# Products of zeros on TensorE: ten instead of seven at the start, and some more in the pauses of the last layer

### What is the reference?

```python
x = _layernorm(x + _L0_gnn_ref(...), axis=-1)   # 8-head attention under the graph's mask, and a feed-forward
x = _layernorm(x + _L1_gnn_ref(...), axis=-1)   # four relations: masks @ x, times a weight each
x = _layernorm(x + _L2_gnn_ref(...), axis=-1)   # graph attention, one head
x = _layernorm(x + _L3_gnn_ref(...), axis=-1)   # graph attention, four heads of 32:

h = (node_feats @ W.T + b).reshape(Bb, Nn, Hh, Cc)
logits = leaky_relu(l_src[:, :, None, :] + l_dst[:, None, :, :], ALPHA)
logits = where(adj_matrix[..., None] == 1, logits, NEG_INF)
probs = softmax(logits, axis=2)
out = einsum('bijh,bjhc->bihc', probs, h)
```

### What does the change do?

Ten products of zeros, in place of seven, stand in front of the first product. For the second graph's steps of layer 3 (`h3`, `targets3`, `turn` of layer 3, `sum3`, `pv3T`) the number of zeros in a planned pause is worked out anew: from the later of PE's planned end and the bank's planned release, up to 0.25 us before the next step's planned start, at 0.215 us each, rounded up, with no least length of the pause. This puts products of zeros into 11 pauses. The order of all other steps is the same.

```diff
-WARMING = 7
+WARMING = 10
 HELD = 3
 PARTS = 3 * HALVES
 WARM_GAP, WARM_SHARE, WARM_COST = 0.8, 0.5, 0.215
+END_ROOM = 0.25
+END_STAGES = "h3", "targets3", "turn", "sum3", "pv3T"
...
             gap = start[step] - free_at
             fill = int(gap * WARM_SHARE / WARM_COST)
-            if fill and gap > WARM_GAP and not turned and free_at > 0:
+            ending = b == BATCH - 1 and stage in END_STAGES and (stage != "turn" or n[0] == 3)
+            if ending:
+                bank_free = end["evac", turned[-2][1], turned[-2]] + HOP
+                fill = math.ceil((start[step] - max(free_at, bank_free) - END_ROOM) / WARM_COST)
+                if fill > 0:
+                    order.append((TENSOR, "warm", 0, (len(turned), fill)))
+            elif fill and gap > WARM_GAP and not turned and free_at > 0:
                 order.append((TENSOR, "first_warm", 0, fill))
             elif fill and gap > WARM_GAP and len(turned) >= 2 and end["evac", turned[-2][1], turned[-2]] + HOP < free_at:
                 order.append((TENSOR, "warm", 0, (len(turned), fill)))
```

More of the change, by code:

```diff
@@ L7 @@
+import math
 from contextlib import ExitStack
```

### Where does the old version spend its time?

The page is one execution under the profiler, slowest core; times in us unless marked ns, Lnnn a source line. Parts: engine busy times, 40 slices in busy tenths (PEclk is TensorE's granted clock), DMA queues, the critical chain, the costliest instruction groups (busy, mean ns, idle before and its releaser), DMA issues.

```text
span 199.3 us, 5243 instructions; the slowest of 8 cores (198.6 to 199.3 us)
## 1 busy us (share of the span) xinstructions
PE 177.4 (89%) x1787; PEld 130.4 (65%) x1787; DVE 170.0 (85%) x534; ACT 154.6 (78%) x321; POOL 47.2 (24%) x72
## 2 busy tenths in 40 slices
PE   6999999999999999999999998699998979367760
PEld 1546665777778888756697896464976858245530
DVE  0188999999898999995577999999998989999984
ACT  2159899989898988853565984079999999999950
POOL 7910099500201212130040143420020032000031
PEclk9999999999999999999999999999999999999995
DMA  4999812489500000000000000000000000000002
GB/s 115 188 172 177 236 53 89 101 141 213 180 2 3 0 3 0 5 2 3 0 2 3 0 0 5 0 0 3 2 0 5 0 3 0 0 26 7 0 3 79
DMA packets 7002, 9.07 MB, mean 46 GB/s; under 512 B 704, under 2 KB 5952, under 8 KB 6976
## 3 DMA queue, kind: packets, MB, share of 16 engines
q1 hardware_dynamic: 4352, 5.71, 11.7%
q0 software_dynamic: 2336, 2.63, 8.6%
q10 hardware_dynamic: 288, 0.39, 0.6%
HBM read 9.52 MB, written 1.31 MB: 54 GB/s over the span
## 4 chain that ended last, share of the span: by engine, by line
PE 63%; DVE 15%; issue 10%; ACT 8%; DMA 2%; POOL 1%; POOLq 0%; DVEq 0%; ACTq 0%
PE tr_ps L866 17%; PE work_ps L1002 10%; PE acc_ps L879 8%; PE work_ps L982 5%; PE scores_ps L911 4%; DVE masked L1340 4%; PE work_ps L971 3%; PE scores_ps L919 3%; DVE probsT L1346 2%; PE work_ps L834 2%; ACT probs L1140 2%; DMA xT_s<-xT_in 2%; DVE stats L1379 2%; ACT probs L1135 2%; ACT masked L1197 2%
## 5 line engine op out<-in xcount | busy, mean ns | idle before, releaser
L866 PE MATMUL tr_ps<-ident,probs 128*128 128x128 f32 x416 | 61.7, 279 | 8.6 <-ACT probs L1140 6.7
L866 PEld LDWEIGHTS tr_ps<-ident,probs 128*128 128x128 f32 x416 | 46.5, 141 | 27.0 <-ACT probs L1140 12.1
L1135 ACT ACTIVATE probs<-masked,negmax 128x512 f32<-128x512 f32 x64 | 44.0, 723 | 3.3 <-DVE negmax L1340 2.2
L765 POOL TENSOR_TENSOR rstd<-mv,half_neg 128x2 f32<-128x2 f32 x23 | 18.3, 796 | 104.9 <-DVE mv L1382 104.7
L1145 ACT ACTIVATE probsT<-tr_ps 128x512 f32<-128x512 f32 x64 | 36.9, 593 | 6.3 <-PE tr_ps L866 5.6
L1340 DVE CUSTOM_DVE_ANT_0 masked<-scores_ps,bias 128x512 f32<-128x512 f32 x46 | 30.6, 685 | 3.6 <-PE work_ps L911 1.2
L1346 DVE COPY probsT<-tr_ps 128x512 f32<-128x512 f32 x40 | 26.9, 684 | 5.5 <-PE tr_ps L866 5.3
L1140 ACT ACTIVATE probs<-masked 128x512 f32<-128x512 f32 x40 | 28.7, 719 | 0.2
L1002 PE MATMUL work_ps<-wide,y_parts 128*128 128x512 bf16 x96 | 23.3, 379 | 2.0 <-DVE y_parts L1471 1.0
L1197 ACT ACTIVATE masked<-masked,st 128x513 f32<-128x513 f32 x32 | 22.0, 721 | 0.3 <-DVE masked L1340 0.3
L879 PE MATMUL acc_ps<-probsT,V 128*32 128x128 f32 x512 | 16.9, 275 | 0.0
(11 more groups left out here) (223 smaller groups left out, 320.4 us busy)
## 6 DMA issues: line engine op xcount, KB each, us to landing
stack<-parts_d SPq DMA_DIRECT2D x8, 192.0 KB, 7.2
rest_s<-rest_w_in SPq DMA_DIRECT2D x1, 901.0 KB, 9.9
parts_d<-scratch SPq DMA_DIRECT2D x6, 128.0 KB, 1.7
more_s<-more_w_in SPq DMA_DIRECT2D x1, 578.0 KB, 8.3
adj_s<-adj_in POOLq DMA_DIRECT2D x1, 512.0 KB, 9.3
adjT_s<-adjT_in POOLq DMA_DIRECT2D x1, 512.0 KB, 13.9
x_s<-x_in SPq DMA_DIRECT2D x2, 256.0 KB, 9.0
stack<-parts_d SPq DMA_DIRECT2D x4, 128.0 KB, 7.8
```

Source lines behind the costliest of these rows:

```text
L765: nc.gpsimd.tensor_tensor(rstd[b][:, rows], mv[b][:, rows, 1], half_neg[:, rows], ALU.pow)\
L866: ins = nc.tensor.transpose(tr[t % 2][:, c * P:(c + 1) * P], probs[:, t % DEEP, c * P:(c + 1) * P], ident[:])
L1135: nc.scalar.activation(probs[:, t % DEEP, :], masked[:, t % DEEP, 0:N], ACT.Exp, bias=negmax[:, t:t + 1], scale=-1.0).then_inc(exp_done, 1)
```

### How long did it take before?

| what | value |
|---|---|
| time, median of 3 runs | 201.88 us (201.81 to 202.17) |
| time of the profiled execution | 201.15 us |
| its span, slowest core | 199.3 us (cores 198.6 to 199.3) |
| span and mean granted clock, core 1 | 199.3 us, 0.972 |
| the same, core 3 | 199.3 us, 0.988 |
| the same, core 5 | 198.6 us, 0.988 |
| PE, DVE, ACT busy on core 3 | 89%, 85%, 78% |
| instructions, PE | 1787 |

### Did it help?

About level: a run takes 0.27% less time than it did.

The changed kernel takes 201.3 us (median of 20 runs) against 201.9 us for the kernel before (median of 20 runs beside them). The ratio is 0.9973, with a 95% interval of 0.9961 to 0.9985: about 0.5 us faster. The profiled execution took 201.53 us, with a span of 199.7 us on its slowest core, and that of the kernel before 201.15 us and 199.3 us: one profile against another does not show the gain, as single executions differ by more and the slowest core is another in each.

A forecast was written before the change was run, and what follows sets the result against it. The slowest core was taken to count, with VectorE and ScalarE full in layer 3 and PE having slack. Sum: 201.9 - 0.4 (head) - 0.1 (clock) + 0.1 (zeros in the way) = 201.5 us, range 200.9 to 202.3.

The forecast's parts named there:

- Head: Before the first product: ten zeros close core 3's pause, first mask about 1.2 us earlier; slowest core gains perhaps 0.4 us net.
- the delay of early cores: Core 5's first product up to 1.3 us later, roughly 0.8 hidden behind GpSimd's memset; 0.0 to 0.3 us on early cores.
- the inference from the spans: Spans 199.3 us (core 3) and 198.6 (core 5): about 0.7 of the 1.24 us first-mask difference reaches the end.
- Layer 3: Second graph's layer 3: keeping the clock up is worth 0 to 0.2 us, as PE has slack; 0.1 in the sum.
- The zeros in PE's way: In layer 3, zeros may delay a transposition by 0.2 us each, mostly absorbed; 0.1 us added in the sum.

### Why was the prediction right in its total and wrong in its shares?

The forecast was 201.5 us, a little faster, and 201.3 us was measured, inside the range of 200.9 to 202.3. The sum that led there was misallocated: 0.4 us was put on the head of the kernel, where no gain was measured, and 0.1 on layer 3, which gave 0.6. That the total came out is luck, since the two errors nearly cancel.

The main cause of the measured gain is the clock in the second graph's layer 3. Products of zeros in PE's pauses there keep it from being granted the half clock (1.2 GHz) between 171 and 180 us; at the half clock VectorE waits for PE's transpositions, and the stretch from the 85th of its 104 masks to the last lasts up to 0.8 us longer. With these zeros alone, and seven at the head as before, the kernel took 201.23 us against 201.85, a ratio of 0.9963 (0.9951 to 0.9976). With the ten at the head alone it took 202.04 us, ratio 1.0002 (0.9989 to 1.0015).

**Head: 0.4 us forecast, nothing measured (-0.3 to +0.2 us of gain by the interval above).** This is the step that failed. Its first half was right: ten zeros in place of seven close PE's pause before its first real product, the full clock comes earlier, and no core's first mask on VectorE is later than about 11.4 us, where one core of eight had had 12.39. The guess that the delay of early cores hides behind GpSimd's memset held too, within the 0.0 to 0.3 us given for it: six cores started their first mask at 11.15 us or 11.16, one at 11.21 and one at 11.40. Its working did not: 1.3 us of delay with 0.8 hidden leaves 0.5 us, and no row was given for the 0.8. Wrong was the inference from the spans: a core with a late start had 199.3 us and one without had 198.6, so I let 0.7 us reach the end and took 0.4 of it for the slowest core. But the slowest core decides, and cores with a punctual start are as late by 98 us: in one profiled execution of each kernel the slowest of eight started its 64th mask at 99.08 us with ten zeros at the head, at 98.72 before and at 99.01 with none at all. The latest of all, 99.14 us (seven zeros at the head and 14 in layer 3), was a core whose first mask had started at 11.15. Up to 1.5 us is lost by one core against another between 25 and 47 us, in a VectorE subtraction that takes 0.68 to 1.77 us depending on when GpSimd's operation beside it begins, and in a wait of up to 1.4 us for a load. Which core that hits, and how hard, depends on when loads land. A late clock is not free, though: with no zeros at the head, those of layer 3 kept, five of eight cores were late, and the kernel took 201.5 us against 201.23 with seven (ratios to the kernel before 0.9990 and 0.9963).

**Layer 3: 0 to 0.2 us forecast, 0.6 us measured (201.85 to 201.23; 0.7 by the ratio).** The mechanism was named, and its size was wrong. The clock was misread first: 0.79 of full speed over 16 us is 6.8 us at the half clock, not the 3.4 us of the prediction. Then I compared whole spans with the granted clock, found no relation, and concluded that PE has slack at either clock. The spans carried the scatter of the stretch between 25 and 47 us, larger than the effect. Measured inside the layer, from the 85th mask to the 104th, the relation is plain: 28.76 us with no half clock, up to 0.5 us more with 3.4 us of it (0.1 at most where the full clock was back by about 177.2 us), and 0.7 to 0.8 us more with 6.8 us. PE has slack there at the full clock and little at the half one: a pair of tiles, 1.25 us at the full clock, took up to 2.2, and single copies by VectorE waited up to 1.0 us for it. I had also taken one core of eight as the case; five of eight were hit in that very profile, and a mean granted clock of 0.979 over all cores and 32 executions, against 0.995 with the zeros, says that it is the rule. With the zeros of layer 3 alone the span averaged over all cores fell by 0.43 us and that of the slowest core by 0.76; with both parts the same two fell by 0.29 and 0.37.

**The zeros in PE's way: 0 to 0.1 us forecast, none measured at the end.** One product delays a mask by 0.24 us at 166.8 us, and four masks later nothing is left of it: counted from the 85th mask, the 89th starts at 10.70 us before (core 5) and 10.94 after (core 3), the 93rd at 14.31 and 14.30. The stretch from the 85th mask to the last takes 28.76 us with 25 zeros as with none, within 0.05.

**Where the zeros must stand.** Zeros in the first five pauses of layer 3 alone, 14 of them, with seven at the head, gave a ratio of 0.9975 (0.9962 to 0.9988) and no half clock before the last product on any core of the profiled execution; those in the last six alone, 11 of them, gave 0.9995 (0.9980 to 1.0009), with the half clock on seven of eight cores. The two intervals overlap, so it is the clock and the stretch between the masks that tell them apart. The zeros have to stand ahead of the fall, which began between 171 and 175 us.

Still open is whether ten zeros in place of seven cost a little: with both parts the ratio was 0.9985 in one comparison and 0.9973 in the other, against 0.9963 for layer 3 alone, and the intervals touch.

### What carries over to other kernels?

Price a fall of the clock (here from 2.4 to 1.2 GHz for 3.4 or 6.8 us) inside the stage where it happens, between two events on the engine that sets the pace, and on each core; whole spans hide it under the scatter of loads. An engine that looks idle for a third of a stage (PE was busy for 10.29 of 16 us on core 3) can be the one that the others wait for as soon as its clock halves, so cheap work ahead of the fall may pay where the slack is small. When the slowest of eight cores is the metric, removing one core's bad start may bring nothing measurable, as here, when other cores are as late for another reason.

### What did the runs show of the hardware?

PE fell to the half clock although it was never idle for long. In the 10 us before the fall on core 1 of the kernel before its pauses were at most 1.44 us, and the half clock began at 171.1 us and lasted 6.8 us (granted clock 0.79 from 168 to 184 us). With products of zeros in the pauses it stayed at 2.4 GHz (1.00 in the same stretch). The Trainium skill, TensorE: Matmul & The Clock Gate, section What's actually happening, says that the throttled clock is the default and that activity lifts the throttle; these runs agree, in that products of zeros count as activity: 0.79 became 1.00.

The same seven zeros bring the full clock at different times, as inferred from how long the same instructions take. In the profile before, seven cores reached it between 5.4 and 7.2 us; core 3, whose PE paused 0.60 us before its first product, reached it only at 10.2. A pause of 0.46 us on core 1 did no such harm. With ten zeros all cores of the profile after had it between 4.3 and 7.2 us.

VectorE's operation on two SBUF operands took 1.77 us when GpSimd's, which also reads SBUF, had started 0.06 us before it; the profile books the whole 1.77 us as busy and not as a wait. On core 7 of the kernel before VectorE's started first, by 0.04 us: then it took 0.68 us, and GpSimd's 1.76 in place of about 1.28. The Trainium skill, SBUF — State Buffer, section Who interferes with whom, says that a tensor_tensor with both inputs in SBUF contends with GpSimd's reads; the trace agrees, in the 1.77 us against 0.68.
